# Moving the state sum between the two candidate steps of a gated recurrent unit

## The edit

VectorE's state sum moves from behind the second candidate step to a place between the first and the second. On ScalarE the high half of that state (`state_hi`) comes ahead of the tanh in all rounds; before, that was so only in the rounds with the norm. No instruction is added or removed, and no wait is changed but in its place.

```diff
@@ ScalarE, gru_round
                     if norm_part:
                         norm_part(u)
-                        if live(2 - u):
-                            state_hi(j, u)
+                    if live(2 - u):
+                        state_hi(j, u)
                     if live(1):
                         t = (j - 1) * 2 + u
                         eng.wait_ge(GR["t2"], at(t))
...
                         eng.activation(WK[:, 6 + u, :], WK[:, 8 + u, :], ACT.Tanh, bias=bcol[:, 2:3], scale=1.0 / WS).then_inc(GR["n"], 1)
-                    if live(2 - u) and not norm_part:
-                        state_hi(j, u)
@@ VectorE, gru_round
                         stt(WK[:, 8 + u, :], PS[:, 6, :], bhn[:, 0:1], WK[:, 8 + u, :], ALU.add, ALU.mult).then_inc(GR["t1"], 1)
-                        eng.wait_ge(GR["t1"], at(t))
-                        eng.wait_ge(GR["gi"], at(t))
-                        tt(WK[:, 8 + u, :], PS[:, 7, :], WK[:, 8 + u, :], ALU.add).then_inc(GR["t2"], 1)
                     if live(2 - u):
                         t = (j - 1) * 2 + u - 1
                         g = ((j - 2 + u) % PAIRS) * 2 + (1 - u)
                         eng.wait_ge(GR["zd"], at(t))
                         tt(HT[:, g, :], WK[:, 6 + (1 - u), :], WK[:, 10 + (1 - u), :], ALU.add).then_inc(GR["h"], 1)
+                    if live(1):
+                        t = (j - 1) * 2 + u
+                        eng.wait_ge(GR["t1"], at(t))
+                        eng.wait_ge(GR["gi"], at(t))
+                        tt(WK[:, 8 + u, :], PS[:, 7, :], WK[:, 8 + u, :], ALU.add).then_inc(GR["t2"], 1)
```

## What the kernel has to compute

```python
def _gru_cell(inp, h, w_ih, w_hh, b_ih, b_hh):
    gi = inp @ w_ih.T + b_ih
    gh = h @ w_hh.T + b_hh
    i_r, i_z, i_n = jnp.split(gi, 3, axis=-1)
    h_r, h_z, h_n = jnp.split(gh, 3, axis=-1)
    r = jax.nn.sigmoid(i_r + h_r)
    z = jax.nn.sigmoid(i_z + h_z)
    n = jnp.tanh(i_n + r * h_n)
    return (1.0 - z) * n + z * h
...
A = (adj != 0).astype(x.dtype)
h = x
for i in range(3):
    m = jnp.einsum('bnd,de->bne', h, weight[i])
    aggr = jnp.einsum('bst,bsd->btd', A, m)
    h = _gru_cell(aggr, h, w_ih, w_hh, b_ih, b_hh)
```

## The kernel as it stood

| | |
|---|---|
| median of 3 runs | 640.77 us (640.5 to 641.17) |
| span of the profiled execution | 640.9 us |
| busy, whole span | PE 486.0 us (76%), DVE 521.0 (81%), ACT 426.1 (66%), POOL 312.3 (49%) |
| 296 to 316 us (rounds without the norm) | PE 19.74 of 20 us, DVE 18.06, ACT 12.36, POOL 11.65, granted clock 1.00 |
| 392 to 406 us (rounds with the norm) | PE 11.66 of 14 us, DVE 13.24, ACT 11.35, POOL 8.00, granted clock 1.00 |

### One profiled run, no edit

How to read it: one execution, slowest core, us unless ns; L and a number is a source line. 1 busy time by engine, 2 the same in 40 slices (tenths; PEclk the granted TensorE clock), 3 DMA queues, 4 the chain that set the end, 5 groups by cost and what they waited for, 6 DMA issues and landing times.

```text
span 640.9 us, 14100 instructions
## 1 busy us (share of the span) xinstructions
PE 486.0 (76%) x3595; PEld 332.8 (52%) x3595; DVE 521.0 (81%) x1231; ACT 426.1 (66%) x988; POOL 312.3 (49%) x304
## 2 busy tenths in 40 slices
PE   2577899965699999999997798843787776348652
PEld 1355687753355555555554454422566666337542
DVE  0795599989489989989899999994359888997882
ACT  2574788783577777655665788866387777635774
POOL 1130146566545556555565555562024564565672
PEclk9755898987899999999999999995699888668996
DMA  6490011111000000000000010111000001101223
GB/s 165 142 267 2 1 51 50 44 57 38 28 2 0 0 0 0 3 0 0 0 0 1 18 50 33 43 40 49 34 1 35 34 33 47 53 33 55 78 78 89
DMA packets 35851, 26.48 MB, mean 41 GB/s; under 512 B 3552, under 2 KB 29664, under 8 KB 35808
## 3 DMA queue, kind: packets, MB, share of 16 engines
q1 hardware_dynamic: 32256, 25.17, 12.3%
q10 hardware_dynamic: 3552, 0.79, 0.6%
HBM read 9.18 MB, written 4.19 MB: 21 GB/s over the span
## 4 chain that ended last, share of the span: by engine, by line
DVE 31%; PE 31%; issue 11%; ACT 9%; POOL 5%; DVEq 1%; ACTq 0%; POOLq 0%
PE PS L319 28%; DVE WK L902 7%; DVE WK L862 4%; DVE stats L872 4%; POOL ipow L1189 3%; PE PS L481 2%; DVE gmx L966 2%; ACT WK L805 2%; ACT WK L612 2%; PE PS L329 1%; ACT WK L686 1%; ACT TP L612 1%; DVE mdif L878 1%; DVE stats L1064 1%; DVE WK L1031 1%
## 5 line engine op out<-in xcount | busy, mean ns | idle before, releaser
L319 PE MATMUL PS<-TP,HW 128*128 (+1 forms) x432 | 119.5, 386 | 3.7 <-issue 1.9
L319 PE MATMUL PS<-WK,CW 128*128 128x512 f16 x432 | 118.8, 385 | 0.0
L1218 POOL TENSOR_TENSOR WK<-HT,WK 128x512 f32<-128x512 f32 x48 | 61.1, 1273 | 110.9 <-ACT WK L749 110.9
L1189 POOL TENSOR_TENSOR ipow<-pvar,half 128x8 f32<-128x8 f32 x32 | 55.9, 1746 | 96.1 <-DVE pvar L862 96.0
L612 ACT ACTIVATE WK<-PS 128x512 f32<-128x512 f32 (+1 forms) x144 | 78.0, 596 | 18.1 <-PE PS L319 18.1
L1221 POOL TENSOR_TENSOR WK<-WK 128x512 f32<-128x512 f32 x48 | 73.7, 1535 | 3.8
L319 PEld LDWEIGHTS PS<-WK,CW 128*128 128x128 f16 (+1 forms) x432 | 42.9, 99 | 52.9 <-issue 3.4
L329 PE MATMUL PS<-idf,WK 128*128 128x128 f32 x192 | 40.3, 356 | 39.2 <-DVE TP L1072 26.7
L749 ACT ACTIVATE WK<-WK,bcol 128x512 f32<-128x512 f32 x48 | 34.5, 718 | 47.8 <-DVE WK L1031 47.8
L319 PEld LDWEIGHTS PS<-TP,HW 128*128 128x128 f16 x432 | 41.0, 99 | 41.9 <-issue 6.8
L902 DVE TENSOR_SCALAR WK<-WK,mean,rstd 128x128 f32<-128x128 f32 x128 | 57.6, 519 | 5.0 <-POOL rstd L1193 2.9
(11 more groups left out here) (119 smaller groups left out, 1142.9 us busy)
## 6 DMA issues: line engine op xcount, KB each, us to landing
X<-WK SPq DMA_DIRECT2D x48, 256.0 KB, 2.3
WK<-in_adj_dram SPq DMA_DIRECT2D x16, 256.0 KB, 4.3
X<-in_x_dram SPq DMA_DIRECT2D x16, 256.0 KB, 4.6
out_dram<-WK SPq DMA_DIRECT2D x16, 256.0 KB, 2.3
NP<-in_L_gnn_w_ih_dram ACTq DMA_DIRECT2D x1, 192.0 KB, 2.8
NP<-in_L_gnn_w_hh_dram ACTq DMA_DIRECT2D x1, 192.0 KB, 2.9
NP<-in_L_gnn_weight_dram ACTq DMA_DIRECT2D x1, 192.0 KB, 3.0
NP<-in_L_gnn_W_dram ACTq DMA_DIRECT2D x2, 64.0 KB, 1.9
```

Of the source, the lines that this page charges most:

```text
L319: return eng.matmul(o, lhsT, rhs, start=start, stop=stop, skip_group_check=True)
L1189: tt(ipow[:, h, :], pvar[:, h, :], half[:], ALU.pow).then_inc(S["pw"], 1)
L1218: tt(WK[:, 10 + u, :], HT[:, g, :], WK[:, 6 + u, :], ALU.subtract).then_inc(GR["d"], 1)
```

## Expected

The prediction took a ring of waits through GpSimd's two products, 5.46 us against TensorE's 4.96 us, as the new pace: 640.8 + 16 + 5 = 662 us. It predicted 661 us, range 649 to 670 us.

## Measured

Slower: a run takes 2.5% more time than it did.

The changed kernel took 656.54 us (median of 4 runs, 655.94 to 657.08) against 640.97 us before (640.5 to 642.0): ratio 1.025, 95% interval 1.0233 to 1.0267, so it is slower by 15.6 us. The profiled execution had a span of 655.3 us. In the changed kernel the state sum is line 1018, the second candidate step 1023, the low half 1035, the tanh 736, the high half 599, and GpSimd's two products 1205 and 1208.

The account below looks back on a forecast made before the run.

Parts of the forecast that it names:

- a ring of waits: Recurrent rounds, one turn per half-round: state sum, candidate step, tanh, two GpSimd products, next state sum; it becomes the pace.
- The ring's size: Rounds without the norm: 5.46 us per turn against TensorE's 4.96 us, so 0.50 us lost per half-round.
- the handoff: Last link, from second GpSimd product to next state sum: about 0.1 us, estimated from the other handoffs.
- The forecast of 16 us for these rounds: Rounds without the norm: 0.50 us times 32 half-rounds is 16 us lost.
- The earlier high half gains nothing.: ScalarE: the earlier high half feeds the low half, which TensorE does not wait for soon; gain nothing.
- TensorE sets the pace before, so nothing else had to be fast.: Most recurrent rounds before: TensorE busy 19.7 of every 20 us, 4.96 us per half-round; VectorE behind with 18.
- The norm rounds: 16 half-rounds with layer norm: the moved state sum waits about 0.45 us, some 0.3 us each not made up; 5 us.
- The rival of 638 us: Second product 1.27 us, ring 5.13 us hidden behind TensorE, norm rounds about 3 us shorter; chance of faster 0.07.

## Review

### Why the prediction was right, and where its steps failed

The forecast was 661 us, slower, from a ring of waits; 656.5 us were measured. The ring is there, but in the changed kernel its slowest path runs over ScalarE's early high half, which the forecast put at nothing, and several sizes were off.

**Main cause of the loss.** The change puts the tanh behind the state sum of the older tile, in two ways at once: the second candidate step, which the tanh needs, now stands behind the sum on VectorE, and the high half of the summed state now stands ahead of the tanh on ScalarE. The sum waits for both GpSimd products of the half-round before, and those wait for the last tanh. In the turn read from the trace this ring takes 5.35 us, and the rounds without the norm went from 4.97 to 5.29 us each, 10.2 us in 32. With GpSimd's second product cut to half the columns (which leaves half of the state at its old values), the changed kernel took 633.4 us in place of 656.5; the same cut in the kernel before took it from 640.0 to 639.1 us, no more than the noise. So the ring through the products is the cost of the change in these rounds, and a later candidate step by itself is not.

**The ring's size.** 5.46 us were forecast: 0.69 us for the state sum, 0.73 from the candidate step to the tanh, 0.99 to the first product, 2.95 for the two products and 0.1 for the handoff. Measured were 0.61, 0.89, 1.02, 2.62 and 0.21 us, together 5.35. The second product was taken at 1.60 us and took 1.27: the longer time had come from VectorE's low half beside it, which now comes earlier. The tanh starts 0.89 us after the candidate step and not 0.73, as ScalarE makes the high half just ahead. The forecast of 16 us for these rounds was therefore too much; 10.2 us were lost.

**"The earlier high half gains nothing."** This step failed, and both ways. With the high half moved alone and VectorE in its old order, the kernel took 650.7 against 640.4 us, and its rounds without the norm 5.29 us each: as much as with the whole change. In the changed kernel, too, the tanh starts when the high half is done, about 0.2 us after the candidate step would have let it. With VectorE's order changed alone the kernel took 663.3 us, 5.50 us for each round without the norm. This is the ring that was forecast, 5.46 us, with the second product at 1.60 us. So the early high half also gives 6.8 us back, by bringing the low half (0.68 us in the changed kernel, 1.43 with VectorE's order alone) out of the products' way. Either part alone makes the kernel slower.

**"TensorE sets the pace before, so nothing else had to be fast."** The second half of this step failed, and the first was not shown by its evidence. With 0.4 us of GpSimd work put ahead of the first product, the kernel before took 653.8 us in place of 640.0. In three of four half-rounds it turned on a ring of its own, 4.89 us on average, without slack: the tanh, the first product, the low half that this product holds up on VectorE, the message's low half and the two candidate steps. These half-rounds grew by 0.40 us with the extra work. In the fourth TensorE paused for about 0.7 us and the others waited for it; those stayed at 5.27 us. TensorE's own work was close behind, 4.78 us: this is what it took for nearly every half-round in the changed kernel with half a product. A busy share of 19.7 of every 20 us could not show this, as the changed kernel shows PE busy for 19.74 of 20 us as well, from 296 to 316 us, in a slower rhythm, with 132 matmuls in that stretch against 139. The Trainium skill warns of this row (Trainium Kernel Development and Optimization, Performance Expectations): matmul busy time is a bad metric for how close a kernel is to roofline, because matmuls are pipelined. This trace agrees, with one and the same share for two rhythms. The chain of waits misled in the same way: it ran through TensorE alone in the kernel before, and also with the extra GpSimd work, which had just made the kernel slower.

**The norm rounds.** 5 us were forecast, 7.5 came. The wait for the product was as forecast, 4.0 us in twelve half-rounds, 0.33 us each against 0.3. The term left out was the layer norm's six tiny steps on VectorE, which the wait moved onto GpSimd's products: they cost 3.4 us more (16.4 against 13.0 us). With the change left out of the norm rounds on VectorE, these rounds took 93.9 us, against 101.8 with it and 94.4 before, and the tiny steps took 12.3 us.

**How near the total came is partly luck.** 21 us were forecast. The rounds without the norm cost 5.8 us less than that sum had, those with it 2.5 us more, and 3.3 us were gained before and behind these stretches, of which 2.3 us have no explanation.

**The other side.** The rival of 638 us supposed a second product of 1.27 us and a ring of 5.13 us hidden behind TensorE. The product did take 1.27 us, but 5.13 us would not have hidden behind the 4.96 us that the forecast itself gave TensorE, and the ring was 5.35 us.

### What to carry to other kernels

Before an operation is moved ahead in an engine's queue, add up the ring that its wait closes, from start to start, with everything that stands behind it in that queue, and do this for every queue that the change touches; slack in a queue is only there while the order keeps the wait off the loop. A busy share near 100% on TensorE does not prove that it is the limit. Count the matmuls in equal stretches, or lengthen one suspected operation on another engine by a known time and look at the half-rounds one by one: an average that grows by less than the added time leaves open whether the operation was in the pace or lay hidden a little behind it. An operation that two engines do beside each other should be looked up in its own row: the low half took 0.68 us or 1.59 us by where it fell.

### What the runs showed of the hardware

A VectorE operation with both inputs in SBUF did not run at a lower rate beside a GpSimd `tensor_tensor`: its end came at a fixed distance behind the end of that product. The low half ended 0.54 or 0.55 us after the first product in three kernels, after 1.18, 1.43 and 1.59 us, and took 0.68 us where no product ran; a 128x8 step with two SBUF inputs took 0.17 us alone and 1.20 us beside a product. In return a product issued while the low half was running took 1.60 us in place of 1.27, and ended 1.13 us after it. VectorE operations with one input in PSUM were not held: the message's low half took 0.68 us beside the second product. The Trainium skill states this rule (SBUF — State Buffer, Who interferes with whom): a VectorE instruction with two SBUF inputs contends with a GpSimd instruction that reads SBUF, and whichever issues first holds the shared ports for its whole length. It adds that one with at most one SBUF input does not contend, outside the 2-port modes, in which it uses both of its port pairs. These rows agree, but for 0.13 us by which the held operation ends earlier than a full wait would make it. A tensor-scalar step of 128x8 with one SBUF input was held as well: 1.25 us beside a product, 0.16 us otherwise. No run here tells whether it ran in a 2-port mode.

What stays open: why TensorE paused for 0.7 us in every fourth half-round of the kernel before, and not with half a product in the changed one; the 2.3 us by which the changed kernel came earlier to the stretch; and which of the two rings paced the kernel with the high half moved alone. No run took the low half out of the product's way with the rest as before.
